# An adaptive-layer-norm transformer block: squares of the last steps moved from GpSimd to ScalarE, and another order of VectorE's and TensorE's work in block 0

## The diff under test

In the last steps ScalarE makes the squares, in three buffers, behind the copy of the same step (the last one ahead of it). GpSimd only adds the squares of steps 0 to 5; those of steps 6 and 7 go to TensorE by themselves, so that it makes three sets of four row sums instead of two. VectorE's write of a hidden tile waits for the square of two steps before, no more for the add. In block 0 the second and third quantising operations of the third weight tensor are cut otherwise and the scale product moves from unit 15 to unit 17, where the transpose of quad 1 comes ahead of it; the six weight turns move from units 20 to 25 to units 21, 23, 25, 27, 29 and 31, and the bounds of the weights are taken in units 22, 24 and 26.

```diff
--- before.py
+++ after.py
@@ -208,9 +208,9 @@
         hid_parts, sq_sum, silu_g, hid_sq = carve(
             neg_area, ([2, HALVES, HALF], F16), ([2, HALF], F32), ([HALF], F32), ([HALF], F32))
 
-        end_tanh, end_hid, end_parts, end_sum, end_silu, end_sq, end_last_sq = carve(
+        end_tanh, end_hid, end_parts, end_sum, end_silu, end_sq = carve(
             probs[:].rearrange("p r a e t -> p (r a e t)"), ([2, BQ], F32), ([2, BQ], F32), ([END_RING, HALVES, BQ], F16),
-            ([BQ], F32), ([BQ], F32), ([BQ], F32), ([BQ], F32))
+            ([BQ], F32), ([BQ], F32), ([3, BQ], F32))
 
         normed_x = [area.rearrange("p (e t n) -> p e t n", e=2, n=D)[:, e]
                     for area in (pos_area, neg_area) for e in range(2)]
@@ -340,8 +340,8 @@
         end_pj = sem("end_pj")
         end_first_pj = sem("end_first_pj")
         end_squared = sem("end_squared")
-        end_last_squared = sem("end_last_squared")
         end_summed = sem("end_summed")
+        end_sq_made = sem("end_sq_made")
         end_y = sem("end_y")
         end_stored = sem("end_stored")
         y_stored = [sem(f"y_stored{h}") for h in range(2)]
@@ -350,9 +350,9 @@
         MISC_N = 4
         M_WO, M_H2, M_RMS0, M_RMS1 = range(MISC_N)
         W_TURNS = 6
-        FIRST_GATE, FIRST_W = range(2)
-        FIRST_TOP, FIRST_BOUNDS = range(FIRST_W + W_TURNS, FIRST_W + W_TURNS + 2)
-        MISC0 = FIRST_BOUNDS + 1
+        FIRST_GATE, FIRST_TOP, FIRST_BOUNDS = 0, 2, 4
+        FIRST_W = (1, 3, 5, 6, 7, 8)
+        MISC0 = 3 + W_TURNS
 
         def misc_at(i, use):
 
@@ -369,12 +369,12 @@
         AT_ATTN3, AT_WO, AT_LN2, AT_H2 = 1, (2, 3), 6, (7, 8)
         AT_ATTN = (9, 17, 25)
         AT_GATE, AT_GATE_COPY = 6, 12
-        AT_TOP, AT_BOUNDS = 27, 29
-
-        AT_QUANTISE = ((0, 1, 2, 3, 4), (6, 7, 8, 10, 11), (13, 14, 15, 18, 19))
+        AT_TOP, AT_BOUNDS, AT_MAKE = 22, 24, 26
+
+        AT_QUANTISE = ((0, 1, 2, 3, 4), (6, 7, 8, 10, 11), (13, 14, 17, 18, 19))
         FIRST_GROUPS, LAST_GROUPS = slice(0, 1024 // GROUP), slice(1024 // GROUP, 2048 // GROUP)
         AT_SCALES = (None, 5, 12)
-        AT_W = 20
+        AT_W = (21, 23, 25, 27, 29, 31)
         AT_FFN = (10, 11, 12, 13, 14, 15, 16, 18, 19, 21, 22, 23, 24, 26, 27, 28)
         AT_NEW_QUAD = (10, 18, 26)
         AT_TOGETHER = (3, 8, 11, 12, 13, 14, 15, 16, 19, 22, 23, 24, 27, 28)
@@ -642,15 +642,10 @@
                 turn(i)
 
 
-            for s in range(HC - 1):
-                pool.wait_ge(end_hid_made, s + 1)
-                hid_s = end_hid[:, s % 2, :]
-                if s == 0:
-                    nc.gpsimd.tensor_tensor(end_sum, hid_s, hid_s, ALU.mult).then_inc(end_squared, 1)
-                else:
-                    steps.then(nc.gpsimd.tensor_tensor(end_sq, hid_s, hid_s, ALU.mult))
-                    nc.gpsimd.tensor_tensor(end_sum, end_sum, end_sq, ALU.add).then_inc(end_squared, 1)
-                pool.wait_ge(end_squared, s + 1)
+            for s in range(1, HC - 2):
+                pool.wait_ge(end_sq_made, s + 1)
+                nc.gpsimd.tensor_tensor(end_sum, end_sum, end_sq[:, s % 3, :], ALU.add).then_inc(end_squared, 1)
+                pool.wait_ge(end_squared, s)
 
 
         @block.scalar
@@ -732,6 +727,13 @@
 
 
 
+            def end_square(n):
+
+                if n >= 4:
+                    act.wait_ge(end_squared, n - 3)
+                nc.scalar.activation(end_sq[:, n % 3, :] if n else end_sum, end_hid[:, n % 2, :],
+                                     ACT.Square).then_inc(end_sq_made, 1)
+
             act.wait_ge(end_turned, 2)
             nc.scalar.activation(h2[:, 0, 0, :], scores_ps[1][:, 0, :], ACT.Identity, bias=mod_cols[:, 2, 0, B - 1:B],
                                  scale=mod_cols[:, 3, 0, B - 1:B]).then_inc(end_h_first, 1)
@@ -748,10 +750,12 @@
                     n = s - 1
                     act.wait_ge(end_hid_made, n + 1)
                     if n == HC - 1:
-                        nc.scalar.activation(end_last_sq, end_hid[:, n % 2, :], ACT.Square).then_inc(end_last_squared, 1)
+                        end_square(n)
                     if n >= END_RING:
                         act.wait_ge(end_pj, n - END_RING + 1)
                     nc.scalar.activation(end_parts[:, n % END_RING, 0, :], end_hid[:, n % 2, :], ACT.Copy).then_inc(end_high, 1)
+                    if n < HC - 1:
+                        end_square(n)
 
 
         @block.tensor
@@ -1001,7 +1005,7 @@
 
             def turn_weights(n):
 
-                misc_start(FIRST_W + n)
+                misc_start(FIRST_W[n])
                 dst = misc_ps[:].bitcast(BF16)
                 if n < 4:
                     pe.wait_ge(quantised, n // 2 + 1)
@@ -1059,18 +1063,18 @@
                         turn_top()
                     elif u == AT_BOUNDS:
                         spread_bounds()
-                    elif AT_W <= u < AT_W + W_TURNS:
-                        turn_weights(u - AT_W)
+                    elif u in AT_W:
+                        turn_weights(AT_W.index(u))
 
             def last_block():
 
                 for u in range(UNITS - LAG, UNITS):
                     weigh(BLOCKS - 1, u)
-                def sum_rows(squares, start):
+                def sum_rows(squares, start, stop):
 
                     for t in range(QT):
                         ins = mm(pv_ps[:, t:t + 1], squares[:, t * P:(t + 1) * P], ones[:, 0:1], start=(start and t == 0),
-                                 stop=not start, skip_group_check=True)
+                                 stop=stop, skip_group_check=True)
                     return ins
 
                 def project_chunk(c, t):
@@ -1136,10 +1140,12 @@
                     if s >= END_LAG:
                         end_project(s - END_LAG)
                 end_project(HC - END_LAG)
-                pe.wait_ge(end_squared, HC - 1)
-                sum_rows(end_sum, True)
-                pe.wait_ge(end_last_squared, 1)
-                sum_rows(end_last_sq, False).then_inc(end_summed, 1)
+                pe.wait_ge(end_squared, HC - 3)
+                sum_rows(end_sum, True, False)
+                pe.wait_ge(end_sq_made, HC - 1)
+                sum_rows(end_sq[:, (HC - 2) % 3, :], False, False)
+                pe.wait_ge(end_sq_made, HC)
+                sum_rows(end_sq[:, (HC - 1) % 3, :], False, True).then_inc(end_summed, 1)
                 for n in range(HC - END_LAG + 1, HC):
                     end_project(n)
 
@@ -1435,9 +1441,9 @@
                     dve.wait_ge(scales_made, r + 1)
                     steps.then(v.tensor_scalar(size.bitcast(U16), w.bitcast(U16), MAGNITUDE, None, ALU.bitwise_and))
                 if op == 1:
-                    steps.then(v.tensor_tensor(by_group(size), by_group(size), over_group(w_cut[:, r, :]), ALU.is_gt))
+                    steps.done(v.tensor_tensor(by_group(size), by_group(size), over_group(w_cut[:, r, :]), ALU.is_gt))
+                    steps.then(v.tensor_scalar(hat.bitcast(U16), w.bitcast(U16), SIGN, None, ALU.bitwise_and))
                 if op == 2:
-                    steps.done(v.tensor_scalar(hat.bitcast(U16), w.bitcast(U16), SIGN, None, ALU.bitwise_and))
                     steps.then(v.tensor_tensor(by_group(size), by_group(size), over_group(w_scale[:, r, :]), ALU.mult))
                 if op == 3:
                     steps.then(v.tensor_tensor(hat.bitcast(U16), hat.bitcast(U16), size.bitcast(U16), ALU.bitwise_or))
@@ -1466,13 +1472,16 @@
                 dve.wait_ge(misc_free, FIRST_TOP + 1)
                 v.tensor_scalar(w_diag[:], ident[0:2, 0:2], w_top[:], None, ALU.mult).then_inc(w_bounded, 1)
 
-            def make_scales():
-
+            def copy_bounds():
 
                 dve.wait_ge(misc_made, FIRST_BOUNDS + 1)
                 steps.done(v.tensor_scalar(bounds[:, 0:B], misc_ps[:, 0:B], 1.0 / F16_TOP ** 2, 2.0 ** -48, ALU.mult, ALU.max))
                 v.tensor_scalar(bounds[:, B:B + 2], misc_ps[:, B:B + 2], GROUP * TERNARY_SLACK * F16_TOP, 2.0 ** -12,
                                 ALU.mult, ALU.max).then_inc(misc_free, 1)
+
+            def make_scales():
+
+
                 dve.wait_ge(misc_free, FIRST_BOUNDS + 1)
                 steps.wait()
                 rsqrt(bounds[:], bound_inv[:], rsq_tmp[:, 0:B + 2], rsq_more[:, 0:B + 2])
@@ -1615,15 +1624,17 @@
                     if u == AT_GATE_COPY:
                         dve.wait_ge(misc_made, FIRST_GATE + 1)
                         v.tensor_copy(ffn_gate[:].rearrange("p b n -> p (b n)"), misc_ps[:]).then_inc(misc_free, 1)
-                    if u == AT_W - 1:
+                    if u == AT_W[0] - 1:
                         bound_weights()
                     if u == AT_TOP:
                         top_weights()
-                    if u == AT_BOUNDS + 1:
+                    if u == AT_BOUNDS:
+                        copy_bounds()
+                    if u == AT_MAKE:
                         make_scales()
```

(8 more changed lines are left out.)

## The computation

```python
h = layernorm(x) * (1 + ca) + sa
x = x + ga * attention(h, wq, wk, wv, wo)
h = layernorm(x) * (1 + cb) + sb
wq_gu = ternary_quant(w_gate_up)          # groups of 64, bf16
gate, up = split(einsum('bsd,hd->bsh', h, wq_gu))
hid = silu(gate) * up                     # 1024 hidden columns
hn = hid * rsqrt(mean(hid * hid, -1) + eps)
x = x + gb * einsum('bsh,dh->bsd', hn, ternary_quant(w_proj))
```

## Where the time went without the edit

| | before |
|---|---|
| median of 3 runs | 418.97 us (418.88 to 419.26) |
| profiled execution | 418.71 us |
| its span | 417.0 us |
| TensorE busy | 390.8 us (94%) |
| ScalarE busy | 304.6 us (73%) |
| VectorE busy | 288.0 us (69%) |
| GpSimd busy | 99.3 us (24%) |
| mean granted clock of TensorE | 0.977 of full speed |

### Profiler output for the unedited kernel

One profiled execution on the slowest core, in us unless ns is written; L12 is line 12 of the kernel. 1 busy time (PEld: TensorE's weight loads), 2 busy tenths in 40 slices (PEclk: granted clock), 3 DMA queues, 4 the chain that ended last, 5 costly groups with the idle time before them and its releaser, 6 DMA issues.

```text
span 417.0 us, 7338 instructions
## 1 busy us (share of the span) xinstructions
PE 390.8 (94%) x2744; PEld 169.5 (41%) x2744; DVE 288.0 (69%) x689; ACT 304.6 (73%) x378; POOL 99.3 (24%) x136
## 2 busy tenths in 40 slices
PE   7999979989999999999999999999999999998964
PEld 6665512113323344343323444433334444364543
DVE  4977978994346567667666676685576766968764
ACT  2546479989997988878879788888888888813430
POOL 3043000000000044243100443441004333400870
PEclk9999979989999999999999999999999999999996
DMA  8944862000000202020300000002000000000001
GB/s 252 356 155 145 254 180 93 0 20 10 10 21 0 59 0 59 2 57 2 108 0 20 2 20 2 19 2 72 0 2 0 2 0 2 2 25 27 1 2 53
DMA packets 17800, 21.23 MB, mean 51 GB/s; under 512 B 2017, under 2 KB 15073, under 8 KB 17761
## 3 DMA queue, kind: packets, MB, share of 16 engines
q1 hardware_dynamic: 16480, 18.62, 14.8%
q0 software_dynamic: 480, 1.57, 1.1%
q10 hardware_dynamic: 800, 0.53, 0.4%
HBM read 13.90 MB, written 6.82 MB: 50 GB/s over the span
## 4 chain that ended last, share of the span: by engine, by line
PE 72%; DVE 10%; ACT 7%; POOL 4%; issue 3%; DMA 1%; SPq 0%; DVEq 0%; POOLq 0%; ACTq 0%
PE pv L922 24%; PE scores L909 13%; PE ffn L962 11%; ACT probs L720 7%; PE ffn L976 6%; PE scores L833 3%; POOL probs L652 2%; PE ffn L853 2%; PE pv L833 2%; POOL probs L651 2%; DMA w_gu_t<-in_L_attn_wv_dram 1%; PE misc L939 1%; PE ffn L939 1%; PE ffn L909 1%; DVE pv_squares L1499 1%
## 5 line engine op out<-in xcount | busy, mean ns | idle before, releaser
L720 ACT ACTIVATE probs<-scores 128x1024 f32<-128x1024 f32 x235 | 229.0, 1033 | 35.7 <-PE scores L909 35.2
L922 PE MATMUL pv<-probs,v_all 128*32 128x512 f32 x1024 | 139.3, 616 | 2.6 <-DVE pv_squares L1499 2.4
L909 PE MATMUL scores<-q_wide_op,k_wide_op 48*128 48x512 f16 x470 | 82.4, 388 | 6.7 <-ACT probs L720 4.6
L909 PEld LDWEIGHTS scores<-q_wide_op,k_wide_op 48*128 48x128 f16 x470 | 19.7, 93 | 94.1 <-ACT probs L720 64.8
L1540 DVE SCALAR_TENSOR_TENSOR w_neg<-w_pos,ffn 128x256 f32<-128x256 f32 x48 | 20.2, 422 | 45.7 <-ACT w_pos L724 45.5
L962 PE MATMUL ffn<-w_stage,w_gu_t 128*128 128x256 f16 x384 | 50.2, 274 | 1.4 <-DVE w_stage L1265 0.8
L962 PEld LDWEIGHTS ffn<-w_stage,w_gu_t 128*128 128x128 bf16 x384 | 33.7, 97 | 38.0 <-issue 33.0
L624 POOL TENSOR_TENSOR w_neg<-w_pos 128x256 f32<-128x256 f32 x42 | 27.4, 653 | 85.1 <-DVE w_pos L1543 85.1
L621 POOL TENSOR_TENSOR w_neg<-w_pos 128x256 f32<-128x256 f32 x6 | 4.0, 668 | 163.8 <-DVE w_pos L1543 111.1
L922 PEld LDWEIGHTS pv<-probs,v_all 128*32 128x32 f32 x1024 | 20.4, 108 | 43.2 <-issue 36.4
L1265 DVE TENSOR_TENSOR w_neg<-w_pos,w_neg 128x256 f16<-128x256 f32 x48 | 34.4, 717 | 1.6
(11 more groups left out here) (229 smaller groups left out, 448.4 us busy)
## 6 DMA issues: line engine op xcount, KB each, us to landing
q_wide_op<-q_scratch SPq DMA_DIRECT2D x32, 96.0 KB, 2.3
k_wide_op<-k_scratch SPq DMA_DIRECT2D x16, 192.0 KB, 3.7
x_sb<-_attn_hidden_states_dram SPq DMA_DIRECT2D x4, 512.0 KB, 8.5
w_stage<-in_L_ffn_w_gate_up_dram SPq DMA_DIRECT2D x2, 1024.0 KB, 13.8
q_scratch<-probs SPq DMA_DIRECT2D x8, 256.0 KB, 2.8
out_dram<-w_stage POOLq DMA_DIRECT2D x6, 256.0 KB, 2.7
w_bf<-in_L_wmod_dram SPq DMA_DIRECT2D x1, 1024.0 KB, 9.2
q_scratch<-probs SPq DMA_DIRECT2D x8, 128.0 KB, 3.2
```

The source lines that it names most:

```text
L720: nc.scalar.activation(probs[:, u % RING, p], scores_bank(i, u, p)[:], ACT.Exp).then_inc(probs_made, 1)
L909: ins = mm(scores_bank(i, u, p)[:, e, :], k_op[rows, 2 * g + p, kt * P:(kt + 1) * P], q_op[rows, i % 2, 2 * g + p, :], start=True, stop=True)
L922: ins = mm(pv_ps[32 * h:32 * h + 32, :], v_all[:, i // 2, g, kt, h // 2, :], probs[:, u % RING, h // 2, h % 2, :], start=(kt == 0), stop=( ...
```

## Forecast, written ahead of the run

Two stretches were taken to bound the time: the last steps (GpSimd's squares and adds) and block 0, where ScalarE sets the pace. 418.97 - 5 (last steps) - 2.2 (block 0) = 411.8 us, range 409.5 to 415.5.

## Timing with the edit

Run time went down by 1.6%.

| | before | after |
|---|---|---|
| median of 6 runs | 418.93 us (416.79 to 419.26) | 411.53 us (411.15 to 413.46) |
| ratio of the runs | | 0.9835 (95% interval 0.9808 to 0.9862) |
| profiled execution, its span | 418.71, 417.0 us | 411.15, 409.3 us |
| block 0 on ScalarE: first exponential to the first one of block 1 that waits over 1.3 us | 71.75 us | 68.10 us |
| of it, ScalarE's waits in the first 10 us | 1.26 us | 0.34 us |

The account below looks back on a forecast made before the run.

Parts of the forecast that it names:

- GpSimd out of the loop: Last steps: ScalarE takes the squares, 0.63 us each, ending VectorE's 3.5 us of waits and the eighth gate-up product's 0.55 us delay.
- No TensorE wait any more: Last steps: TensorE was counted with no wait, where it had waited 2.86 us for the seventh add.
- The clock: Last steps: granted clock stays full through 24 row-sum products at 0.11 us; if it falls, the sums cost 2.6 us more.
- the count: Last steps at full clock: sums end near 403.0, root at 405.2 against 410.94 before, 5.7 us less; 5 us taken.
- the late eighth product: Last steps: TensorE's eighth gate-up product started at 397.35, 0.55 us later than one TensorE period after 394.20.
- the split: Block 0: 2.2 us saved, about 1.8 us by the transpose first and about 0.4 by spreading the weight turns.
- the spread turns: Block 0: spreading five weight turns that cost ScalarE 0.23 us each saves about 0.4 of 1.15 us.
- The other side: One-column sums lower the clock, giving back 5 us; late turns delay block 1 by 2 us net: 421 us; slower 0.05.

## Looking back

### Why the prediction was right on the total, and where its steps missed

The kernel went from 418.93 to 411.53 us; 411.8 was forecast. The main cause is in the last steps: with the squares on ScalarE, and step 6's squares summed by TensorE itself, VectorE no more waits for GpSimd's add (3.5 us before, none after) and TensorE no more waits 2.86 us for the last add before the row sums. With that part alone the kernel took 413.53 us where the one before took 418.63, 1.07% less (0.42 to 1.71%). The rest is block 0: with its part alone the kernel took 417.06 us against 418.90, 0.43% less (0.19 to 0.67%).

Two stretches are compared below. That of the last steps goes from their first gate-up product to the first gated tile and took 31.29 us before. That of block 0 goes from ScalarE's first exponential there to block 1's first long wait, less ScalarE's waits in the first 10 us, and took 70.49 us before.

- **GpSimd out of the loop: right, with most of the size.** The forecast had TensorE's eighth gate-up product 0.55 us earlier; measured from the first one it is 0.41 us earlier (17.70 to 17.29). The squares cost ScalarE 0.62 us each and no table load.
- **What removed the 2.86 us wait is not parted.** No run separates the move of the squares from the third set of row sums. The square of step 6 ends at 396.87 us in the kernel after; an add of 1.27 us behind it would end at 398.14 at the earliest (an estimate from these two rows), 0.98 us after the row sums began. So the third set has a share in it.
- **"No TensorE wait any more": missed, by little.** TensorE still waits 0.30 us ahead of the sixth projection, and its weight load 0.25 us ahead of the sixth gate-up product, both for VectorE. The remainder (two inputs in on-chip memory) takes 1.24 to 1.59 us where GpSimd's add is running as it starts and 0.68 to 0.69 where it is not. The wait of 0.30 us ends with a remainder of 1.29 us, and that of 0.25 us stands behind a remainder of 1.59 us, which held up the next `silu` and `hid`. `hid` itself, which reads one of its inputs from the banks that TensorE writes, keeps its 0.75 us beside an add. The Trainium skill's page SBUF — State Buffer, section "Who interferes with whom", says that a VectorE instruction with two inputs in that memory contends with a GpSimd instruction that reads it; the trace agrees, with these numbers. So `hid` no longer waits for GpSimd's adds, but the remainder is still slowed by them, and what stands behind it comes late.
- **The clock: the fall was foreseen, its price was not.** The forecast counted 5.7 us for the last steps at full clock, put a fall at 2.6 us in the row sums alone, and took 5. At a clock of 1.00 through the sums the stretch was 5.25 us shorter than before (with the part of the last steps alone) and 5.13 shorter (with sums of 128 columns instead of one): the count was about half a us too high, most of it the late eighth product and the 0.30 us wait. In the profiled execution of the whole change the clock fell to 0.50 inside the sums and the stretch was 3.97 us shorter. The sums took 3.37 us instead of 2.74 and the two projections behind them 3.57 instead of 1.91, but only 1.2 to 1.3 us of this reached the first gated tile, as VectorE's root runs beside the projections. With the part of the last steps alone the clock fell too, behind the sums, and there the root, not TensorE, set the end of the stretch, so that this fall cost nothing up to the first gated tile.
- **The same code met the fall at different places**: inside the sums in one execution, in the seventh projection in another, at about 1.9 and 3.3 us behind the start of the sums (estimates from the mean clock of the windows, 0.80 over 3.9 us and 0.59 over 2.6 us, with 1.00 and 0.50 as the two levels). The Trainium skill's page TensorE: Matmul & The Clock Gate, Part 1, says that the window over which activity is judged runs freely and does not start with the kernel, so that the transition varies from run to run; the two traces fit that. What brings the clock down while TensorE is busy stays open.
- **Block 0: the step that missed is the split, and with it the mechanism.** The forecast gave the transpose 1.8 us and the spread turns 0.4, as two savings that add. Moving only the transpose ahead made block 0's stretch 0.97 us longer (the time, 420.09 us against 418.63, ratio 1.0028 with 0.9993 to 1.0064, is not clear of no change): TensorE's 1.70 us wait for quad 1's bank went away and a wait of 2.47 us for the first weight copy came. VectorE has the same work ahead of that copy in either order, so TensorE, which now made the first turn 3.98 us ahead of the copy instead of 0.72, waited there. Moving only the turns won 0.89 us. Both together won 2.67 us by block 0's part alone and 2.73 in the whole change. The two are one change: TensorE needs later turns to use the time that the earlier transpose gives it. With the transpose first and the turns merely one unit later, the new wait was 0.6 us and the stretch 1.60 us shorter than before.
- **The total is in part luck: the misses had opposite signs.** Between the two profiled executions block 0 brought 2.73 us where 2.2 were forecast, the last steps 3.97 where 5 were, and 0.92 of the 7.7 us between them belongs to neither: it comes of a clock drop at block 0's start, which comes and goes between executions of the same code (ScalarE's early waits were 1.26 us in the kernel before and none in the kernel with the last steps alone, whose block 0 is the same).
- **The other side did not come.** The forecast's way to a slower kernel was that the clock's fall gives the whole 5 us back and late turns hold up block 1. The fall took 1.2 to 1.3 us, and from block 1's first long wait to the last steps both kernels take 252.9 us.

### What to carry to other kernels

Where an engine works through a list in order, moving one operation back takes away a wait only if the next thing that somebody waits for on that list comes no later than it is needed; look it up, and move its consumer too. An operation that two waits depend on should be taken out of the dependent loop first (here: the squares), and what is left to the slow engine (here: the adds) should be checked for what it does to its neighbours. Where executions scatter by more than the effect, read the stretch that the edit acts on from several traces, and compare the time only for the whole.

### What was not expected of the hardware

Row sums of 128 columns took 2.84 us for twelve products against 2.74 for one column at full clock. The weight loads were busy nearly all that time (3.06 of 3.10 us, by the window around the sums), so the loads rather than the columns seem to set the pace; no run shows it apart. In the execution with 128 columns the clock stayed at 1.00 behind the sums, while in the two executions with one column and the squares on ScalarE it fell, in the sums or behind them. That the wide sums make the kernel faster is not shown: it took 412.43 us against 411.53, from two series whose intervals against the kernel before overlap.
